# Self features computed first and transposed, values added by tiled matmuls, output stored transposed

### What does this kernel compute?

```python
def _gat_attention(self_feat, cond_adj, label_bias, Wq, bq, Wk, bk, Wout, bout):
    kv = self_feat[:, :ng]                                    # ng = 20
    qh = (self_feat @ Wq.T + bq).reshape(B, N, H, dh)
    kh = (kv @ Wk.T + bk).reshape(B, ng, H, dh)
    aff = jnp.einsum('bnhd,bmhd->bnhm', qh, kh) * (1.0 / np.sqrt(dh))
    mask = cond_adj[:, :, None, :] > 0
    aff = jnp.where(mask, aff, NEG) + label_bias[:, :, None, :]
    w = jax.nn.softmax(aff, axis=-1)
    out_t = jnp.einsum('bnhm,bmf->bnhf', w, kv)
    out = jnp.einsum('bnhf,hgf->bnhg', out_t, Wout) + bout.reshape(H, F // H)
    return out.reshape(B, N, F)

row_zero = v.sum(-1) == 0
q_exp = jnp.where(row_zero[..., None], 0.0, q[:, None, :])
self_feat = jnp.concatenate([v, q_exp], axis=-1) @ W_self.T + b_self
output = self_feat
for d in range(2):
    A = adj_f if d == 0 else jnp.swapaxes(adj_f, 1, 2)
    A = A[:, :, :20, :]
    output = output + _gat_attention(self_feat, A.sum(-1), A @ w_bias + b_bias,
                                     Wq[d], bq[d], Wk[d], bk[d], Wout[d], bout[d])
return v + jax.nn.relu(output)
```

### What was edited?

The whole kernel is rewritten around 16 supergroups of 256 rows. Self features are computed first, transposed (features on partitions, 256 rows as columns), from `w1T` as the stationary operand. The logits are computed from these self features (split to `sh`, `sl`) and a smaller fold `t_hi`, `t_lo` of Wq with the keys; the product of Wq and W_self is gone. The softmax weights lie 64 columns apart for each head and are transposed two heads at a time. The values are fp32 matmuls with 42 contraction rows and 32 output rows each, added to the self features in PSUM. ScalarE does the maximum with zero out of PSUM, GpSimd adds x, and the output is stored transposed (the host turns it back). The condition is summed by GpSimd instead of a VectorE reduction. The loops are unrolled.

```diff
 # tensor engine, before
-            def logits(i, k, b, first=False):
...
-                    for a, g in ((xh, g_hi), (xh, g_lo), (xl, g_hi)):
...
-            def self_rows(i, k):
...
-                for c in range(KC):
-                    for a, g in ((xh, ws_hi), (xh, ws_lo), (xl, ws_hi)):
-                        last = mm(outP[k % 2][:, :], a[:, s, c, :], g[:, c, :], ...)
...
-            def values(i, k, b):
...
-                    last = mm(outP[k % 2][:, e * BF:e * BF + n], wT[:, e * P:(e + 1) * P],
-                              vblk[:, b, e * BF:e * BF + n], False, e == NB - 1)
 # tensor engine, after
+            def self_rows(g, r):
+                pe.wait_ge(xh_ready, g + 1)
+                pe.wait_ge(xl_ready, g + 1)
+                free(pe, relu_ready, 2 * (g - 2) + r + 1)
+                for e in range(2):
+                    c = 2 * r + e
+                    cs = slice(c * P, (c + 1) * P)
+                    o = sP[g % 2][:, r, e * SN:(e + 1) * SN]
+                    for k in range(KC):
+                        mm(o, w1_hi[:, k, cs], xh[:, k, :], e == 0 and k == 0, False)
+                        mm(o, w1_hi[:, k, cs], xl[:, k, :], False, False)
+                        last = mm(o, w1_lo[:, k, cs], xh[:, k, :], False, k == KC - 1)
+                last.then_inc(s_done, 1)
+            def logits(t, first, end):
...
+                for c in range(first, end):
+                    pe.wait_ge(sh_ready, 2 * g + c // 2 + 1)
+                    pe.wait_ge(sl_ready, 2 * g + c // 2 + 1)
+                    for a, m in ((sh, t_hi), (sh, t_lo), (sl, t_hi)):
+                        for h in range(2):
+                            mm(lgP[:, h, 0:HALF], a[:, c, ns], m[:, b, c, h * HALF:(h + 1) * HALF],
+                               c == 0 and a is sh and m is t_hi, False)
+            def turned(t):
+                pe.wait_ge(wz_ready, t + 1)
+                pe.wait_ge(w_ready, t + 1)
+                free(pe, wT_ready, 2 * t)
+                for e in range(NBLK):
+                    last = nc.tensor.transpose(trP[0:WR, e // 4, e % 4 * P:(e % 4 + 1) * P],
+                                               w_flat[t % 2][:, 2 * e * WB:2 * e * WB + WR], ident[:, :])
+                last.then_inc(tr_done, 1)
+            def values(g):
+                b = g // SPB
+                pe.wait_ge(wT_ready, 4 * (g + 1))
+                pe.wait_ge(vt_in, 16 * VT_DMAS)
+                for e in range(NBLK):
+                    for r in range(2):
+                        rs = slice(r * WB, r * WB + WK)
+                        last = mm(sP[g % 2][e % 4 * DH:(e % 4 + 1) * DH, r, e // 4 * SN:(e // 4 + 1) * SN],
+                                  vt[rs, b, e * DH:(e + 1) * DH], wT[rs, e, :], False, True)
+                last.then_inc(pv_done, 1)
...
+            for g in range(NSG):
+                logits(2 * g, 0, KC)
+                if g == 0:
+                    consts(1)
+                edges(2 * g)
+                if g >= 1:
+                    turned(2 * g - 1)
+                logits(2 * g + 1, 0, 2)
+                if g >= 1:
+                    values(g - 1)
+                else:
+                    value_rows()
+                logits(2 * g + 1, 2, KC)
+                edges(2 * g + 1)
+                if g + 1 < NSG:
+                    if g == 0:
+                        pe.wait_ge(v_ready, ND)
+                    self_rows(g + 1, 0)
+                turned(2 * g)
+                if g + 1 < NSG:
+                    self_rows(g + 1, 1)
+                    turn_edges(g + 1)
+            turned(NT - 1)
+            values(NSG - 1)
 # scalar engine, after
+            def self_hi(g, r):
+                act.wait_ge(s_done, 2 * g + r + 1)
+                free(act, lg_done, 2 * g)
+                nc.scalar.activation(sh[:, 2 * r:2 * r + 2, :], sP[g % 2][:, r, :]..., ACT.Copy).then_inc(sh_ready, 1)
+            def rectify(g):
+                act.wait_ge(pv_done, g + 1)
+                free(act, stored[g % 2], 32 * (g // 2))
+                for r in range(2):
+                    nc.scalar.activation(outb[:, g % 2, r, :], sP[g % 2][:, r, :], ACT.Relu).then_inc(relu_ready, 1)
 # vector engine
-                nc.vector.scalar_tensor_tensor(outb[:, k % 2, :], outP[k % 2][:, :], 0.0, x_sb[:, k, :],
-                                               ALU.max, ALU.add).then_inc(fin_ready, 1)
+            def self_lo(g, r):
+                dve.wait_ge(sh_ready, 2 * g + r + 1)
+                nc.vector.tensor_tensor(sl[:, 2 * r:2 * r + 2, :], sP[g % 2][:, r, :]...,
+                                        sh[:, 2 * r:2 * r + 2, :].bitcast(F32), ALU.subtract).then_inc(sl_ready, 1)
...
+            for g in range(NSG):
+                n = g // 2 + 1
+                more = n < NGR
+                shift(2 * g)
+                if more:
+                    edge_bias(n, *((0, 3) if g % 2 == 0 else (6, 9)))
+                weigh(2 * g)
+                shift(2 * g + 1)
+                if g + 1 < NSG:
+                    self_lo(g + 1, 0)
+                if more and g % 2 == 1:
+                    edge_bias(n, 9, L)
+                    edge_rows(n)
+                if g + 1 < NSG:
+                    row_flags(g + 1)
+                weigh(2 * g + 1)
+                if more and g % 2 == 0:
+                    edge_bias(n, 3, 6)
+                if g + 1 < NSG:
+                    self_lo(g + 1, 1)
+                if more and g % 2 == 1:
+                    edge_cap(n)
 # GpSimd, after
+            def split_lo(g):
+                pool.wait_ge(xh_ready, g + 1)
+                free(pool, s_done, 2 * g)
+                nc.gpsimd.tensor_tensor(xl[:, :, :], xT_sb[g % 3], xh[:, :, :].bitcast(F32), ALU.subtract)...
+            def add_x(g):
+                for r in range(2):
+                    pool.wait_ge(relu_ready, 2 * g + r + 1)
+                    o = outb[:, g % 2, r, :].rearrange("p (c n) -> p c n", c=2)
+                    nc.gpsimd.tensor_tensor(o, o, xT_sb[g % 3][:, 2 * r:2 * r + 2, :], ALU.add).then_inc(fin_ready, 1)
+            for g in range(NSG):
+                if g + 1 < NSG:
+                    split_lo(g + 1)
+                if g >= 1:
+                    add_x(g - 1)
+                if g % 2 == 0 and g // 2 + 1 < NGR:
+                    conditions(g // 2 + 1)
```

More of the change, by code:

```diff
@@ L39 @@
 KC = F // P
+HC = P // DH
+N20 = B * NG
+NV = N20 + B
+SN = 256
 TPG = 4
[L41 to L50, removed]
+WB = 64
+WK = DM + 2
+WR = WB + WK
+NBLK = H // 2
+CR = 96
+CN = 4
+VK = CR + 2 * CN
 NEG = -9000000000000000.0
@@ new lines, in build @@
+        t_lo = sb("t_lo", [P, B, KC, HM], F32R)
+        rep = sb("rep", [P, B, HM], F32R)
+        vt = sb("vt", [P, B, NBLK * DH])
+        area_a = sb("area_a", [P, 2 * KC * F])
+        w1_raw = area_a[:, 0:KC * F].rearrange("p (c n) -> p c n", c=KC)
+        w2_raw = area_a[:, KC * F:2 * KC * F].rearrange("p (c n) -> p c n", c=KC)
+        logit = [area_a[:, k * HM:(k + 1) * HM] for k in range(2)]
+        w_flat = [area_a[:, 2 * HM + k * H * WB:2 * HM + (k + 1) * H * WB] for k in range(2)]
@@ new lines, in build @@
+        w_both = area_a[:, 2 * HM:2 * HM + 2 * H * WB].rearrange("p (k e n) -> p k e n", k=2, n=WB)
+        area_b = sb("area_b", [P, ND * KC * F])
+        wk_raw = area_b[:, :].rearrange("p (d c n) -> p d c n", d=ND, c=KC)
+        xT_0 = sb("xT_0", [P, KC, SN])
+        xn_0 = sb("xn_0", [P, 2, F])
+        xT_sb = [xT_0[:, :, :]] + [area_b[:, j * KC * SN:(j + 1) * KC * SN].rearrange("p (c n) -> p c n", c=KC)
+                                   for j in range(2)]
+        xn_sb = [xn_0[:, :, :], area_b[:, 2 * KC * SN:2 * KC * SN + 2 * F].rearrange("p (k n) -> p k n", k=2)]
@@ L189, in build @@
[L189 to L215, removed]
@@ L223, in free @@
+        relu_ready = sem("relu_ready")
+        NFOLD = KC * KC
+        CHUNKS = (0, 2, 1, 3)
+        VT_DMAS = 4 * B + 2 * B * ND
         def free(eng, s, n):
-            if not (isinstance(n, int) and n <= 0):
+            if n > 0:
                 eng.wait_ge(s, n)
-        folds = [(ic, c) for ic in (0, KC, *range(1, KC)) for c in range(KC)]
-        MIDDLE = 7
-        vb01P = trP[:, 0, 256:256 + 2 * P]
         block = ctx.enter_context(nc.Block())
@@ new lines, in _ @@
+            for k in range(KC):
+                sp.dma_start(w2_raw[:, k, :], w2T[k * P:(k + 1) * P, :]).then_inc(w2_in[k], 16)
+            sp.dma_start(adj_sb[:, :, :, :], adj[0]).then_inc(adj_in, 16)
+            sp.dma_start(wk_raw[:, 0, :, :], wkT[0].rearrange("(c p) n -> p c n", p=P)).then_inc(wk_in[0], 16)
+            sp.dma_start(xn_sb[0], xn[0]).then_inc(xn_in[0], 16)
+            sp.dma_start(wk_raw[:, 1, :, :], wkT[1].rearrange("(c p) n -> p c n", p=P)).then_inc(wk_in[1], 16)
+            for c in CHUNKS:
+                for d in range(ND):
+                    sp.dma_start(wq_raw[:, d, c, :], wq[d, c * P:(c + 1) * P, :]).then_inc(wq_in[c], 16)
@@ new lines, in _ @@
```

(202 more changed lines are left out.)

883 lines of the change are left out of this document (297 added, 586 removed).

### Where does the old version spend its time?

How to read it: one execution, slowest core, us unless ns; L and a number is a source line. 1 busy time by engine, 2 the same in 40 slices (tenths; PEclk the granted TensorE clock), 3 DMA queues, 4 the chain that set the end, 5 groups by cost and what they waited for, 6 DMA issues and landing times.

```text
span 347.2 us, 6542 instructions
## 1 busy us (share of the span) xinstructions
PE 336.4 (97%) x2098; PEld 302.5 (87%) x2098; DVE 292.9 (84%) x535; ACT 132.7 (38%) x295; POOL 77.9 (22%) x115
## 2 busy tenths in 40 slices
PE   4999999999999999999999999999999999999996
PEld 3877767989998999899989998999899989998895
DVE  6876974989798989898989888988898889888782
ACT  5886446422423332333333333333333333333321
POOL 8100002112222222222222222222222222222200
PEclk9999999999999999999999999999999999999999
DMA  7997060042225322442144224422442245130201
GB/s 237 366 328 275 1 245 9 14 135 93 91 68 190 122 93 69 173 134 91 60 169 146 78 73 166 149 68 83 162 146 61 98 150 161 63 123 13 80 32 60
DMA packets 22090, 42.30 MB, mean 122 GB/s; under 512 B 4115, under 2 KB 4115, under 8 KB 22076
## 3 DMA queue, kind: packets, MB, share of 16 engines
q1 hardware_dynamic: 22076, 42.12, 35.9%
HBM read 33.53 MB, written 8.39 MB: 121 GB/s over the span
## 4 chain that ended last, share of the span: by engine, by line
PE 59%; DVE 27%; issue 5%; ACT 5%; DMA 2%; DVEq 1%; ACTq 0%; SPq 0%
PE outP L307 25%; PE lgP L307 23%; DVE cond L720 7%; PE auxP L307 4%; PE trP L493 4%; DVE m_sb L742 4%; DVE mx L749 3%; DVE w L770 3%; DVE m_sb L751 3%; PE trP L307 3%; ACT rs_junk L554 2%; ACT xh L551 2%; DVE m_sb L786 2%; DVE vb L708 1%; DMA xT_sb<-in_wqT 1%
## 5 line engine op out<-in xcount | busy, mean ns | idle before, releaser
L904 POOL TENSOR_TENSOR xl<-xT_sb,xh 128x512 fp32r<-128x512 f32 x32 | 41.3, 1291 | 234.5 <-ACT xh L551 234.5
L626 ACT ACTIVATE m_sb<-trP 128x512 f32<-128x512 f32 x32 | 19.1, 598 | 122.3 <-PE trP L493 122.3
L307 PE MATMUL lgP<-g_hi,xh 128*128 (+1 forms) x256 | 61.0, 320 | 0.4 <-DVE m_sb L742 0.3
L307 PE MATMUL lgP<-g_hi,xl 128*128 (+1 forms) x256 | 58.4, 310 | 0.0
L307 PE MATMUL lgP<-g_lo,xh 128*128 (+1 forms) x256 | 58.2, 309 | 0.0
L307 PE MATMUL outP<-ws_hi,xh 128*128 128x512 f32 x128 | 52.8, 412 | 0.0
L307 PE MATMUL outP<-ws_lo,xh 128*128 128x512 f32 x128 | 50.2, 392 | 0.0
L307 PE MATMUL outP<-ws_hi,xl 128*128 128x512 f32 x128 | 50.2, 392 | 0.0
L307 PEld LDWEIGHTS outP<-vblk,m_sb 128*128 128x128 f32 x384 | 47.7, 192 | 2.4
L617 ACT ACTIVATE m_sb<-m_sb 128x640 f32<-128x640 f32 x32 | 23.6, 739 | 63.0 <-DVE m_sb L751 35.2
L307 PE MATMUL outP<-vblk,m_sb 128*128 (+2 forms) x384 | 45.4, 268 | 0.0
(11 more groups left out here) (168 smaller groups left out, 517.7 us busy)
## 6 DMA issues: line engine op xcount, KB each, us to landing
xT_sb<-in_xT SPq DMA_DIRECT2D x32, 256.0 KB, 2.9
x_sb<-in_x SPq DMA_DIRECT2D x32, 256.0 KB, 2.8
out<-m_sb SPq DMA_DIRECT2D x32, 256.0 KB, 2.0
adj_sb<-in_adj SPq DMA_DIRECT2D x8, 880.0 KB, 4.5
xT_sb<-in_wqT SPq DMA_DIRECT2D x6, 256.0 KB, 4.7
xT_sb<-in_wselfT SPq DMA_DIRECT2D x4, 256.0 KB, 4.4
x_sb<-in_wselfT SPq DMA_DIRECT2D x4, 256.0 KB, 4.8
x_sb<-in_wkT SPq DMA_DIRECT2D x4, 256.0 KB, 3.9
```

Source lines behind the costliest of these rows:

```text
L307: return nc.tensor.matmul(o, a, b, start=start, stop=stop, skip_group_check=True)
L626: nc.scalar.activation(wT[:, 0:4 * P], trP[:, 0, :], ACT.Copy).then_inc(tr_copied, 1)
L904: nc.gpsimd.tensor_tensor(xl[:, s, :, :], xT_sb[:, s, :, :], xh[:, s, :, :].bitcast(F32), ALU.subtract).then_inc(xl_ready, 1)
```

### How long did it take before?

| | us |
|---|---|
| measured time, median of 3 | 349.28 |
| span of the profiled execution | 347.2 |
| PE busy in it | 336.4 (97%) |
| PEld busy | 302.5 (87%) |
| DVE busy | 292.9 (84%) |
| ACT busy | 132.7 (38%) |
| POOL busy | 77.9 (22%) |
| chain that ended last, by engine | PE 59%, DVE 27%, issue 5%, ACT 5%, DMA 2% |

### What happened to the run time?

Run time went up by 1.9%.

The changed kernel takes 356.08 us (median of 4, 355.34 to 357.72) against 349.45 us before (349.06 to 350.24): ratio 1.0193, interval 1.0157 to 1.0228. It is slower by about 1.9%, where 336 us was forecast, 3.8% faster.

The account below looks back on a forecast made before the run. The prediction took the loop over tiles to be bound by TensorE, with VectorE close behind. It summed 45 + 11 - 6 + 32 x 8.6 + 9 = 334 us of span, 336 us as a time, range 324 to 352.

Parts of the forecast that it names:

- 6 us done earlier: Ahead of the loop: the first self rows, 6 us, are already done before the second constants and value rows end.
- the first and the last term: Of the forecast's sum: 45 us to the first logits, and 9 us for the drain at the end.
- First logits at 45 us: Ahead of the loop: dropped Wq and W_self products (22 us) and most weight splits bring the first logits at 45 us.
- 9 us for the drain: At the end of the kernel, after the 32 tiles: the drain adds 9 us to the span.
- VectorE falls by about 0.8 us a tile: In the loop: VectorE loses condition reduction, final maximum-and-add and split multiply, gains self features' low part; net about 0.8 us less.
- ScalarE and GpSimd stay far below the period: In the loop: these two engines' work stays far below the time of one tile, forecast at 8.6 us.
- 8.6 us a tile: In the loop: TensorE's self features, logits, transposes and values sum to about 8.3 us, 8.6 with waits.
- the 0.3 us set aside for waits: In the loop: the step from about 8.3 us of summed TensorE work to 8.6 us a tile with waits.
- About 11 us: Between first logits and loop: the second constants and the fp32 value rows take about 11 us.
- The way to the other side that was named: In the loop: tiled fp32 values overlap in pairs or not, 1.8 to 3.5 us a tile, 365 to 420 us; slower: 0.17.
- the self matmuls would cost 0.12 us each: In the loop: 24 self matmuls of 256 columns replace 12 of 512, at 0.12 us each, 2.9 us.

### Why was the prediction wrong?

**Main cause.** The kernel came out slower, not faster, because of the work that GpSimd got: the addition of x and the condition sums beside the low parts of x. While GpSimd runs, it holds up VectorE's operations, above all those with both inputs in SBUF, and late VectorE results hold up TensorE in the loop. TensorE's work for four tiles fell from 34.67 to 33.98 us, but its waits rose from 0.33 to 1.16 us, and four tiles took 35.14 us against 34.97 before. With the addition and the sums left out the kernel took 350.2 us and four tiles 34.27; with GpSimd idle in the loop (all tiles then use the low part of x of the first two) 347.8 us, 0.5% faster than before (ratio 0.9947, interval 0.9917 to 0.9977), and four tiles 33.82. The change itself took 356.1 and 356.9 us in two comparisons: the 8 to 9 us between are more than all that it is slower by. About 1.5 us of them is not the blocking but the last addition at the end; the loop alone fell by 8.3 us. A second cause is the low clock of TensorE, worth an estimated 7 to 8 us ahead of the loop and 1 to 2 at the end. Held up by filler matmuls, whose own time eats most of that, and with GpSimd at work the kernel took 352.6 us at best, still more than before; what a high clock at no cost would give, no run shows.

**Where the 20 us against the forecast lie** is another matter. The sum was 45 us to the first logits, 11 for constants and value rows, 32 tiles at 8.6 less 6 us done earlier, and 9 for the drain, 334 us of span; the profiled span is 353.6. The first logits came 9.9 us late, the drain took 7.0 us more, the constants and value rows with the wait between them 1.4 us more. What is left for the tiles, up to the last tile's first softmax operation, is 270.4 us against 269.2. So the blocking used up what the loop would have saved, and the miss itself stands in the first and the last term.

**"First logits at 45 us" failed:** they came at 54.9. It gave no reason for holding the full clock throughout. TensorE ran at 1.2 GHz from 26 to 43 us, falling there while it was fed short matmuls with no gap over 0.42 us: the key products took 12.1 us where the passes before them, at the upper level, give 7.0, and the first 16 fold passes 4.6 instead of 2.2. That is 7 to 8 us. With fillers of 512 columns between the short ones the clock stayed up and a key pass took 0.10 us instead of 0.19; with GpSimd idle as well the kernel took 342.3 us against 347.8 without fillers, 2.1% faster than before (ratio 0.9788, interval 0.9739 to 0.9836). The fillers alone gave 352.6 and 353.2 us in two executions and about 358 in two others, so alone their gain is less certain. TensorE also stood idle for 0.4, 1.4 and 1.1 us in waits for VectorE and ScalarE there; how much of that the 45 us had counted, the forecast does not say. The Trainium skill, "TensorE: Matmul & The Clock Gate", Part 1, says the gate follows how busy TensorE has been; here the profile's busy share was full (2.00 of 2.00 us) while the clock stood at 0.50, so that share does not foretell it.

**"9 us for the drain" failed too:** from the last tile's first softmax operation to the end took 16.0 us, against 13.6 before. Before, the last self features ran under the last softmax. Now TensorE has nothing to do for 4.7 us, its clock falls, the last values take 2.0 instead of 1.0 us, and behind them ScalarE's maximum and GpSimd's additions (2.5 us) stand in a row where one VectorE operation of 0.7 us stood.

**"VectorE falls by about 0.8 us a tile" failed.** Counting operations at their old durations gave that. By the windows it fell from 31.37 to 31.00 us for four tiles, 0.1 us a tile; with GpSimd idle it was 25.6 for four tiles, 1.4 us a tile less. The subtraction of the maximum went from 0.83 to 1.15 us on average, the weights' multiplication took 1.36 where it took 0.83 without GpSimd's addition and sums, the cap 2.41 instead of 0.33. "ScalarE and GpSimd stay far below the period" was true (16.6 and 15.8 of 35.1 us) and beside the point: what counts is what GpSimd's time does to another engine. The Trainium skill, "SBUF — State Buffer", section "🔬 SBUF: two separate sides", says the two engines share a port pair as an exclusive lock and that a VectorE operation with two SBUF inputs contends with a GpSimd operation that reads SBUF. The trace agrees: 2.41 us for a 0.33 us operation, ending 0.2 us after GpSimd's, while operations with a PSUM input and reductions kept 0.82 us.

**"8.6 us a tile" was too little** for the same reason, but not by much: measured 8.78 in the steady loop. The work in it was right (8.3 forecast, 8.5 measured); the 0.3 us set aside for waits was what the blocking took. Without GpSimd's work a tile took 8.46.

**"About 11 us" for the second constants and the value rows** was nearly right: 3.7 us and 7.0 us in the trace, and 1.6 us of waiting for the first softmax between them.

**The way to the other side that was named did not happen.** The tiled values (matmuls of 42 rows and 32 columns in eight places of the array) did not run in pairs or one by one: 32 passes took 1.02 us, where a pass of 256 columns takes an estimated 0.22 us alone (from 0.136 for 160 columns), so about seven ran at a time. The Trainium skill, "TensorEngine Tiling (Array Packing)", section Key Properties, says that different tiles can load weights and multiply in parallel; the trace agrees. That the self matmuls would cost 0.12 us each was right as well.

The forecast of a faster kernel, at 0.80, rested on durations of before carried over one by one. The clock and the blocking changed those durations by their new surroundings, and the end was priced without following its last stage operation by operation.

### What carries over to other kernels?

Before work is moved to GpSimd, look at what VectorE does at that time: in these traces VectorE operations with both inputs in SBUF, and two kinds with a single small input, grew by up to as long as GpSimd's ran, and GpSimd's low average load (38%) does not show it. A look at the trace before the change is enough: there a VectorE operation of 0.22 us took 0.74 beside GpSimd. The longest GpSimd operation here (2.39 us) cost the most on a single operation; where one is needed, let it meet VectorE's reductions or its reads of PSUM, which kept their times. A long stretch of matmuls of few columns (here 40 and 42) can run at the lower clock though the busy share is full, so its price should be bounded by both levels. Before moving an operation back to a loaded engine, look at who waits for the buffer that it frees: with the maximum and the addition of x put back on VectorE the kernel took 366.5 us against 356.9, though the multiplication and the subtraction fell to 0.83 us each. Price the last stage by itself: follow what stands in a row behind the last matmul.

### What was not expected of the hardware?

- TensorE's clock fell though the longest gap in the 13 us before was 0.42 us, and stayed at 0.50 through windows that read 2.00 of 2.00 us busy; what ran before and in them were matmuls of 42 and 40 columns.
- How early it falls is not fixed. Of ten executions without GpSimd's addition and sums, five with a mean granted clock of 0.960 or 0.961 took 348.7 to 349.9 us and five with 0.955 or 0.956 took 350.6 to 352.1. In two traces the 64 key passes took 12.1 us in one and 13.9 in the other.
- At the start of the span the windows give a clock of 1.00, but 256-column matmuls follow each other at 0.21 us until 15.7 us and at 0.12 us after. That looks like the lower level until then, though no view shows it.
- Eight places of the array in use, about seven at a time, in plain fp32: 16 matmuls of 256 columns in 1.02 us, while one row's own duration reads 0.38 us.
- GpSimd can hold up even a VectorE operation of two elements on each partition: 0.74 us instead of 0.22.
